# Grouped 3x3 convolution of the front stage: three fp32r products of a split image replaced by native fp32 in 32x32 array tiles, with one padded image per buffer and two buffers

**Trace summary.** The page is one execution under the profiler, slowest core; times in us unless marked ns, Lnnn a source line. Parts: engine busy times, 40 slices in busy tenths (PEclk is TensorE's granted clock), DMA queues, the critical chain, the costliest instruction groups (busy, mean ns, idle before and its releaser), DMA issues. The chain is left out here.

```text
span 4115.9 us, 63277 instructions
## 1 busy us (share of the span) xinstructions
PE 3426.1 (83%) x18320; PEld 2765.2 (67%) x18320; DVE 2330.5 (57%) x7949; ACT 1624.4 (39%) x2970; POOL 679.7 (17%) x616
## 2 busy tenths in 40 slices
PE   8999868888888888898898888889546633999999
PEld 6777656776776776676676677677334422788888
DVE  4555457656567667667666766755335541444444
ACT  2222145445355455355445445534224321333333
POOL 3444302022022022012202202101100023000000
PEclk9999989888889899899898998978656656999999
DMA  2323344233233223323323323322043322212221
GB/s 66 117 97 111 103 106 114 80 93 85 71 91 87 86 81 92 85 76 89 99 77 94 86 77 93 83 66 76 16 147 117 122 65 56 84 68 86 92 92 62
DMA packets 256135, 358.83 MB, mean 87 GB/s; under 512 B 42576, under 2 KB 205280, under 8 KB 251872
## 3 DMA queue, kind: packets, MB, share of 16 engines
q1 hardware_dynamic: 245472, 333.52, 27.5%
q0 software_dynamic: 10496, 23.61, 2.4%
HBM read 132.38 MB, written 88.28 MB: 54 GB/s over the span
## 5 line engine op out<-in xcount | busy, mean ns | idle before, releaser
L1223 DVE CUSTOM_DVE_ANT_0 a_gain<-a_ps_sc,a_gain 128x256 f32<-128x256 f32 x2048 | 771.5, 422 | 340.9 <-ACT a_gain L1017 210.9
L1507 PE MATMUL a_ps_sc<-a_k_st,a_q_st 128*128 128x256 f32 x4096 | 836.3, 339 | 133.8 <-DVE a_mx L1223 108.0
L1017 ACT ACTIVATE a_gain<-a_ps_sc 128x512 f32<-128x512 f32 x1024 | 599.9, 598 | 668.6 <-PE a_ps_sc L1507 560.3
L1507 PEld LDWEIGHTS a_ps_sc<-a_k_st,a_q_st 128*128 128x128 f32 x4096 | 639.8, 216 | 287.3 <-DVE a_mx L1223 174.3
L887 POOL DMA_INDIRECT a_xr<-xn_tok,a_pick_row x80 | 77.2, 965 | 1811.2 <-DVE a_pick_row L1264 1717.8
L424 PE MATMUL f_ps_conv<-f_pad_hi,f_w_hi 128*128 128x512 f32 x576 | 240.9, 418 | 3.9 <-DVE f_w_lo L389 3.9
L425 PE MATMUL f_ps_conv<-f_pad_lo,f_w_hi 128*128 128x512 f32 x576 | 235.9, 409 | 0.0
L426 PE MATMUL f_ps_conv<-f_pad_hi,f_w_lo 128*128 128x512 f32 x576 | 235.2, 408 | 0.0
L2517 DVE TENSOR_TENSOR s_act_f<-s_silu,s_ps_gu 128x512 f32<-128x512 f32 x128 | 88.1, 688 | 249.7 <-ACT s_silu L2461 249.7
L1599 PE MATMUL a_ps_w<-a_d_hi,a_hot 128*128 128x256 f32 (+1 forms) x640 | 228.7, 373 | 1.0 <-issue 1.0
L1574 PE MATMUL a_ps_w<-a_probT,a_v_tok 128*128 128x128 f32 (+1 forms) x1536 | 211.9, 297 | 0.4 <-ACT a_probT L1048 0.4
(11 more groups left out here) (270 smaller groups left out, 6921.2 us busy)
## 6 DMA issues: line engine op xcount, KB each, us to landing
a_q_st<-a_q_hi SPq DMA_DIRECT2D x256, 128.0 KB
a_q_st<-a_q_lo SPq DMA_DIRECT2D x256, 128.0 KB
f_xin<-x SPq DMA_DIRECT2D x32, 512.0 KB, 3.6
t_tok<-f_t_sb SPq DMA_DIRECT2D x16, 1024.0 KB, 6.4
xn_tok<-f_xn_sb SPq DMA_DIRECT2D x16, 1024.0 KB, 4.5
a_xn<-xn_tok SPq DMA_DIRECT2D x16, 1024.0 KB, 5.3
a_k_st<-a_ks_hi SPq DMA_DIRECT2D x512, 32.0 KB
a_k_st<-a_ks_lo SPq DMA_DIRECT2D x512, 32.0 KB
```

What stands on the lines that cost most here:

```text
L1017: act.activation(gain[:, u % 2].rearrange("p a s -> p (a s)"), ps_sc[:, u % 2, 1, :], ACT.Relu).then_inc(s_gain, 1)
L1223: ins = dve.tensor_tensor_reduce(gain[:, u % 2, j, :], ps_sc[:, u % 2, 0, HALF * j:HALF * j + HALF], gain[:, u % 2, j, :], 1.0, NEG, ALU.a ...
L1507: ins = pe.matmul(ps_sc[:, u % 2, part, HALF * j:HALF * j + HALF], q_st[:, s, P * i:P * i + P], k_st[:, s, j, HALF * part:HALF * part + HA ...
```

**Starting point.**

| what | value |
|---|---|
| measured time, median of 3 | 4107.42 us |
| profiled execution, span | 4115.9 us |
| PE busy in the span | 3426.1 us (83%) |
| first convolution matmul starts | 20.07 us |
| last convolution matmul starts | 493.70 us |
| store of the last normed tokens is issued | 508.81 us |
| engines busy, 200 to 300 us | PE 98.83, DVE 59.23, ACT 22.34, POOL 44.20 us |
| granted TensorE clock, 200 to 300 us | 1.00 |

**Task.**

```python
def conv(x, W, b):                  # 8 groups of 32 channels in, 32 out, 3x3, pad 1
    out = conv_general_dilated(x, W.reshape(256, 32, 3, 3), padding 1, feature_group_count=8)
    out = (out + b.reshape(-1)[None, :, None, None]).reshape(B, G, gout, L)
    return out.transpose(0, 1, 3, 2).reshape(B, G * gout, 32, 32)   # mixes channel and position in a group
x = x + conv(_gn(x), L0_conv_W, L0_conv_b)       # _gn: group norm, 32 groups of 8 channels
t = _to_tokens(x)                                # (B, 1024, 256)
t = t + attention(_ln_t(t), ...)
t = t + ffn(_ln_t(t), ...)
```

**Change tried.** The high and low parts and all work on them are gone. The normed image is written straight to one fp32 padded buffer, two of which alternate. Each tap is sixteen matmuls of a 32x32 weight block over 512 positions (32 rows by 16 columns), each at its own array tile: row tile `q` is the group within a half, column tile `j` the half and the left or right part of the image. The sum fills four PSUM banks, one for each `q`, which are all drained before the next image. The input is loaded a second time in the layout of the result; the bias is added there in place. The layer norm's last pass moves from VectorE to ScalarE, and image statistics are taken for both halves together.

```diff
-        w_all = sb("w_all", [P, HALVES, TAPS, P])
-        w_hi = sb("w_hi", [P, HALVES, TAPS, P], F32R)
-        w_lo = sb("w_lo", [P, HALVES, TAPS, P], F32R)
...
-        xin = sb("xin", [P, HALVES, T])
-        xres = sb("xres", [P, HALVES, T])
-        xnf = sb("xnf", [P, HALVES, T])
-        pad_hi = sb("pad_hi", [P, HALVES, PADW, PADW], F32R)
-        pad_lo = sb("pad_lo", [P, HALVES, PADW, PADW], F32R)
-        tT = sb("tT", [P, HALVES, T])
+        xin = sb("xin", [P, 2, HALVES, T])
+        xres = sb("xres", [P, 2, 4, CHUNK])
+        pad = sb("pad", [P, 2, HALVES, PADW, PADW])
+        tT = sb("tT", [P, 2, 4, CHUNK])
...
-        ps_conv = ctx.enter_context(nc.psum_tensor("f_ps_conv", [P, HALVES, T], F32))
+        ps_conv = ctx.enter_context(nc.psum_tensor("f_ps_conv", [P, 4, CHUNK], F32))
...
+        xr_v = x.rearrange("b (h q i) r w -> b h i q (r w)", h=HALVES, q=4)
...
+        def drive(eng, body, head, tail):
+            for b in range(head):
+                body(b, b // 2, b % 2)
+            with eng.Fori(head // 2, (B - tail) // 2) as k:
+                body(2 * k, k, 0)
+                body(2 * k + 1, k, 1)
+            for b in range(B - tail, B + 2):
+                body(b, b // 2, b % 2)
...
+            def load(b, k, s):
+                for h in range(HALVES):
+                    if later(k):
+                        sp.wait_ge(pad_ok, unit(b - 2, h) + 1)
+                    sp.dma_start(xin[:, s, h, :], x_v[bass.ds(b, 1), h].rearrange("a p f -> (a p) f")
+                                 ).then_inc(x_in[s][h], 16)
+            def load_residual(b, s, steady=True):
+                if later(b):
+                    sp.wait_ge(xres_in, 64 * b)
+                if steady:
+                    sp.wait_ge(tT_ok, 2 * b - 2)
+                for h in range(HALVES):
+                    for c in range(2):
+                        j = 32 * (2 * h + c)
+                        sp.dma_start(xres[j:j + 32, s, :, :],
+                                     xr_v[bass.ds(b, 1), h, :, :, CHUNK * c:CHUNK * c + CHUNK].rearrange("a i q f -> (a i) q f")
+                                     ).then_inc(xres_in, 16)
             def store(b):
                 sp.wait_ge(t_ok, 4 * b + 4)
...
+            def body(b, k, s):
+                if exists(b + 2 if isinstance(b, int) else b):
+                    load(b + 2, k + 1, s)
+                if exists(b - 1 if isinstance(b, int) else b):
                     store(b - 1)
-            load(1, 0)
-            body(0, B)
-            with sp.Fori(1, B - 2) as b:
...
+            def biased(b, s):
+                pool.wait_ge(xres_in, 64 * b + 64)
+                for a in range(2):
+                    at = xres[:, s, 2 * a:2 * a + 2, :].rearrange("p q (w o) -> p q w o", o=GOUT)
+                    pool.tensor_tensor(at, at, bias_t[:, 2 * a:2 * a + 2, None, :].broadcast_to([P, 2, WIDE, GOUT]), ALU.add
+                                       ).then_inc(xres_ok, 1)
...
-            def normalise(b, h):
-                n = unit(b, h)
-                act.wait_ge(shift_ok, n + 1)
-                if later(b):
-                    act.wait_ge(lo_ok, n - 1)
-                    act.wait_ge(hi_ok, n - 1)
-                act.activation(xnf[:, h, :], xin[:, h, :], ACT.Identity, bias=g_shift[:, h:h + 1],
-                               scale=g_rstd[:, h:h + 1]).then_inc(xnf_ok, 1)
-                act.wait_ge(xnf_ok, n + 1)
-                if later(b):
-                    act.wait_ge(conv_ok, n - 1)
+            def normalise(b, s, h):
+                act.wait_ge(shift_ok, b + 1)
+                if not isinstance(b, int) or b > 1:
+                    act.wait_ge(conv_ok, b - 1)
                 else:
-                    act.wait_ge(w_zero, 3)
-                act.activation(pad_hi[:, h, 1:HH + 1, 1:WW + 1],
-                               xnf[:, h, :].rearrange("p (i j) -> p i j", j=WW), ACT.Copy).then_inc(hi_ok, 1)
+                    act.wait_ge(pad_zero, 2)
+                act.activation(pad[:, s, h, 1:HH + 1, 1:WW + 1], xin[:, s, h, :].rearrange("p (i j) -> p i j", j=WW),
+                               ACT.Identity, bias=g_shift[:, h:h + 1], scale=g_rstd[:, h:h + 1]).then_inc(pad_ok, 1)
...
+                    for c in range(2):
+                        ins = act.activation(t_sb[:, 4 * c + r, :], ps_tok[:, r % 2, c, :], ACT.Copy)
+                    ins.then_inc(t_ok, 1)
...
+            def layer_out(b):
+                act.wait_ge(l_shift_ok, b + 1)
+                if later(b):
+                    act.wait_ge(xn_stored, 16 * b)
+                for i in range(TILES):
+                    ins = act.activation(xn_sb[:, i, :], t_sb[:, i, :], ACT.Identity, bias=l_shift[:, i:i + 1],
+                                         scale=l_rstd[:, i:i + 1])
+                ins.then_inc(xn_ok, 1)
+            def body(b, k, s):
+                known = isinstance(b, int)
+                if not known or exists(b + 1):
+                    normalise(b + 1, 1 - s, 0)
+                    normalise(b + 1, 1 - s, 1)
+                if not known or exists(b - 2):
+                    layer_out(b - 2)
+                if not known or exists(b - 1):
                     tokens(b - 1)
...
-            def low_part(b, h):
-                n = unit(b, h)
-                dve.wait_ge(hi_ok, n + 1)
-                dve.tensor_tensor(pad_lo[:, h, 1:HH + 1, 1:WW + 1],
-                                  xnf[:, h, :].rearrange("p (i j) -> p i j", j=WW),
-                                  pad_hi[:, h, 1:HH + 1, 1:WW + 1].bitcast(F32), ALU.subtract).then_inc(lo_ok, 1)
...
+            def turn(b, s):
+                dve.wait_ge(conv_ok, b + 1)
+                if not isinstance(b, int) or b > 1:
+                    dve.wait_ge(tok_ps, 4 * b - 4)
+                for q in range(4):
+                    ins = dve.transpose(tT[:, s, q, :].rearrange("p (w o) -> p w o", o=GOUT),
+                                        ps_conv[:, q, :].rearrange("p (i w) -> p w i", w=WIDE))
+                    if q % 2:
+                        ins.then_inc(turned, 1)
...
+            def body(b, k, s):
+                known = isinstance(b, int)
+                back, front, two = (exists(b - 1) if known else True, exists(b + 1) if known else True,
+                                    exists(b - 2) if known else True)
+                if back:
+                    turn(b - 1, 1 - s)
+                if front:
+                    up = k + s
+                    for h in range(HALVES):
+                        statistics(b + 1, up, 1 - s, h)
+                    deviations(b + 1)
+                if two:
+                    layer_stats(b - 2)
+                if front:
+                    variance(b + 1)
+                if two:
+                    layer_norm(b - 2)
...
+            def group_means(b):
+                pe.wait_ge(mv_ok, 2 * b + 2)
+                if later(b):
+                    pe.wait_ge(var_ok, b)
+                pe.matmul(ps_g[:, 0:HALVES], gavg[:, :], g_mv[:, :, 0], start=True, stop=True).then_inc(gmean, 1)
+            def group_variances(b):
+                pe.wait_ge(sq_ok, b + 1)
+                pe.matmul(ps_g[:, HALVES:2 * HALVES], gavg[:, :], g_sq[:, :], start=True, stop=True).then_inc(gvar, 1)
+            def conv(b, s, front):
+                pe.wait_ge(pad_ok, 2 * b + 2)
+                if later(b):
+                    pe.wait_ge(turned, 2 * b)
+                pe.sem_inc(conv_begun, 1)
                 for tap in range(TAPS):
-                    i, j = 16 * c + tap // 3, tap % 3
-                    hi = pad_hi[:, h, i:i + 16, j:j + WW]
-                    lo = pad_lo[:, h, i:i + 16, j:j + WW]
-                    pe.matmul(out, w_hi[:, h, tap, :], hi, start=(tap == 0), stop=False)
-                    pe.matmul(out, w_hi[:, h, tap, :], lo, start=False, stop=False)
-                    ins = pe.matmul(out, w_lo[:, h, tap, :], hi, start=False, stop=(tap == TAPS - 1))
-                if c == 1:
-                    ins.then_inc(conv_ok, 1)
-            def tokens(b):
+                    y, z = tap // 3, tap % 3
+                    for q in range(4):
+                        for j in range(4):
+                            h, c = j // 2, j % 2
+                            ins = pe.matmul(ps_conv[32 * j:32 * j + 32, q, :], w_all[32 * q:32 * q + 32, h, tap, :],
+                                            pad[32 * q:32 * q + 32, s, h, y:y + HH, WIDE * c + z:WIDE * c + z + WIDE],
+                                            start=(tap == 0), stop=(tap == TAPS - 1), tile_position=(32 * q, 32 * j))
+                    if front and tap == 3:
+                        group_means(b + 1)
+                    if front and tap == 5:
+                        group_variances(b + 1)
+                ins.then_inc(conv_ok, 1)
...
+            def tokens(b, s):
                 pe.wait_ge(tT_ok, 2 * b + 2)
                 for r in range(4):
```

(276 more changed lines are left out.)

41 lines of the change are left out of this document (8 added, 33 removed).

**Outcome.** Run time went down by 3.1%.

The changed kernel takes 3986.31 us (median of 4, 3968.11 to 4034.06), against 4104.22 us (median of 4) for the kernel before; the ratio is 0.9694 with a 95% interval of 0.9661 to 0.9727. One execution, of 4034 us, was slow behind the front: the ratio leaves it out, without it the median is 3980.40 us (a gain of 124 us in place of 118 us), and as it is the one that was traced, the front is judged by its own marks and not by the span.

A forecast was written before the change was run, and what follows sets the result against it. PE was taken to bound the front, the only stage changing; sixteen images falling from 29.6 to 17 us save 200 us, plus a few microseconds at the start, giving 3905 us, range 3845 to 4010 us.

The forecast's parts named there:

- PE bounded the front: Front, before the change: PE is the limit, about 29.6 us an image, 26 us of them 108 convolution matmuls.
- The convolution at 10 to 12 us: Front, PE: nine taps at 0.87 us cost 7.8 us side by side; imperfect overlap and 144 weight loads make 10 to 12.
- The other side, column tiles that do not overlap: Front, PE: a row group's four column tiles run serially, 35 us an image, kernel about 4190 us; chance of slower 0.10.
- About 15 us an image by PE alone, with the token transposes hidden under the drain of the banks: Front, PE: convolution plus 3.5 us draining four PSUM banks, token transposes falling under the drain; PE alone allows 15 us.
- 17 us an image: Front: period expected after the change, from several limits between 12 and 15 us with in-order queues between them.
- in-order queues: Front, between engines: queues linking the limits of 12 to 15 us, given as a reason to expect 17 us an image.
- GpSimd at about 12 us and DMA at about 13 us, close behind: Front: GpSimd has 9.7 us of additions and about 2.5 us small work; DMA moves 4 MB an image, about 13 us.
- A chain of about 14 us from the statistics to the next convolution, only partly hidden: Front: statistics, group matmuls, scales and normalisations before the next convolution take about 14 us, only partly hidden.
- A few microseconds at the start: Start of the front: a few microseconds gained because no weights are split.

**Why the prediction was right, and where a step of it failed.**

The kernel went from 4104.22 to 3986.31 us. The forecast was 3905 us with a range of 3845 to 4010 us and a chance of 0.88 for faster; direction and range held, and the gain of 118 us was 0.6 of the roughly 200 us forecast. Of the 82 us that are missing, 52 us are the period of an image, 21 us the tail behind the last convolution, and about 9 us lie behind the front. The main cause of the gain is that the sixteen 32x32 array tiles run side by side: the convolution of an image fell from about 26 us to 12 us, and with the same native fp32 convolution put on the full array, and all else of the change kept, it took 32.5 us, the image 35.2 us and the kernel 4238 us, slower than before the change. The rest of the change without the tiles would have lost.

- **PE bounded the front: right.** PE waited 2.3 us in 200 us of the front of before, and the front went with its work.
- **The convolution at 10 to 12 us: right, at the upper end.** The forecast took 0.87 us for a native fp32 matmul of 512 columns from four records of an attention line, and nine rounds of sixteen tiles with imperfect overlap. Measured for 144 matmuls are 11.5 to 12.8 us in six images of the changed kernel, 12.0 us on average. One after the other, at 0.87 us each, they would need an estimated 144 x 0.87 = 125 us, so the tiles bring a factor of 10.4 on average and of 10.9 in the quickest image. The Trainium skill, "TensorE: Matmul & The Clock Gate", section "Why this matters for your kernels", gives a measured speedup of 10.6 for sixteen 32x32 tiles at 512 columns; the trace agrees, with 10.4 to 10.9 in fp32.
- **The other side, column tiles that do not overlap: did not happen.** It would have needed 31 us of matmuls an image.
- **About 15 us an image by PE alone, with the token transposes hidden under the drain of the banks: the size was right, the overlap wrong.** The banks were drained 2.7 us after the convolution (3.5 us forecast), but the transposes need PSUM that ScalarE must empty, and the forecast looked at PE's and DVE's share and a short wait only. ScalarE's queue had the norm's last pass in front of the copies (4.04 us, moved there by this change, and behind a wait of 2.2 us), since one buffer of tokens was both read by that pass and written by the copies. PE waited 5.95 us an image for it. With two token buffers and the copies first, the period was 15.4 us, the front ended at 293 us in place of 387 us, and the kernel took 3890.65 us. That this is near the 3905 us forecast for the change itself is partly luck: over sixteen images its period was 15.1 us where 17 us was forecast, while its tail was 11 us longer than before the change and the stages behind the front took 3618 us against 3602 us, where the forecast had nothing for either. The Trainium skill, "TensorEngine Tiling (Array Packing)", section "PSUM Bottleneck", warns that tiling speeds up TensorE but not the evacuation of PSUM, which may become the bottleneck. The trace agrees that PE waits for an evacuation, 51.0 us of 200; here the copies themselves were short (four in 1.21 us), and their place in the queue cost the time.
- **17 us an image: the term that was mis-sized.** A lump of 2 us stood for "in-order queues" over limits of 12 to 15 us. In steady state the image took 21.7 us on average; over all sixteen it took 20.4 us, so that this term gave 148 us and not 200 us.
- **GpSimd at about 12 us and DMA at about 13 us, close behind: GpSimd sized rightly, DMA a little low, and neither set the period.** GpSimd's additions took 2.36 and 2.35 us, and all its work 12.0 us an image. DMA at 0.67 to 0.68 of 21.7 us is about 14.6 us an image. With the second load of the input cut to a thirty-second from the third image on, DMA's share fell from 0.68 to 0.47 and the front by 6 us; with two token buffers, and all of GpSimd's and DMA's work kept, the period fell to 15.4 us.
- **A chain of about 14 us from the statistics to the next convolution, only partly hidden: it was hidden.** In the trace of the changed kernel a padded image was ready at 192.9 us, and the convolution that reads it began at 201.9 us, when the token transposes before it were through.
- **A few microseconds at the start: wrong.** The first convolution matmul starts at 20.07 us before and at 20.14 us after. The split of the weights is gone, but PE now waits 9.15 us for the constants. Last among them is the bias, which no matmul reads and which takes sixteen small loads in place of eight.
- **The tail: missing from the sum.** From the last convolution to attention's first load it is 20.2 us before and 41.1 us after. The norm now lags two images, and each of the last passes waits for the store of the one before (8.2 and 7.6 us, below). That is 21 us given back, as much as a sixth of the 127 us by which the front is shorter.

The tail of the changed kernel in its timeline:

```profile
362.21 4.04 ACT L288 ACTIVATE f_xn_sb<-f_t_sb,f_l_shift,f_l_rstd 128x256 f32<-128x256 f32 x8 [8.21 <-DMA xn_tok<-f_xn_sb]
...
377.36 4.04 ACT L288 ACTIVATE f_xn_sb<-f_t_sb,f_l_shift,f_l_rstd 128x256 f32<-128x256 f32 x8 [7.63 <-DMA xn_tok<-f_xn_sb]
```

What stays open is how the tail divides: a second buffer for the normed tokens was not tried. Nor were the three fp32r products tried in array tiles, so that the gain is shown for tiles with native fp32 and not for the choice of native fp32. Nor is it settled why the untouched stages behind the front took 3602 us in the trace of before and 3612 to 3645 us in the five traces with a changed front. PE's busy time there grew with them (2952 us before, 2967 to 3001 us in the five) at a granted clock of 0.84 to 0.85 in place of 0.86, and VectorE's did not; what lowers the clock is not shown. The front is 127.4 us shorter, and the medians differ by 118 us.

**What to carry to other kernels.**

For grouped work with 32 channels in and out, tiles of the array at sixteen positions turned native fp32 from the slowest of three forms into the fastest: 12 us an image here, where three full-array fp32r products took 26 us and native fp32 on the full array 32.5 us. When PE's part shrinks to less than half, walk every queue once in its new order: find what each engine does ahead of the operation that frees PE's next buffer, and give that buffer a second copy before anything else is moved onto the engine. Count the tail as well as the period, since a deeper pipeline drains more slowly.

**What the runs showed of the hardware that was not expected.**

The wait for ScalarE (5.95 us an image, in which PE had nothing to run) costs more than its length. The granted clock in windows of 2 us of the changed kernel (columns: stretch, length, PE, PE weight load, DVE work on the convolution, clock, DMA share, GB/s):

```profile
180.00:182.00 2.00, 1.51 (x33) 0.55 (x34) 0.00 (x0) 0.61 0.00 0
182.00:184.00 2.00, 2.00 (x82) 1.21 (x66) 0.00 (x0) 1.00 0.83 281
...
186.00:188.00 2.00, 2.00 (x64) 0.60 (x37) 0.00 (x0) 1.00 1.05 259
...
192.00:194.00 2.00, 0.00 (x0) 0.00 (x0) 1.90 (x4) 1.00 1.09 344
194.00:196.00 2.00, 0.00 (x0) 0.00 (x0) 0.61 (x2) 0.81 1.05 426
196.00:198.00 2.00, 0.00 (x0) 0.00 (x0) 0.00 (x0) 0.50 0.20 80
...
202.00:204.00 2.00, 2.00 (x42) 0.68 (x51) 0.00 (x0) 0.50 0.09 31
```

From 196 us on the clock is 0.50 of full speed, the 1.2 GHz level, and the convolution that begins at 201.91 us begins at that level; the one before it began at 180.49 us in a window with a clock of 0.61. The first four taps of that earlier one take 185.49 - 180.49 = 5.0 us, and in the six images between 180 and 302 us they take 5.0 to 6.3 us, 5.6 us on average. With two token buffers, where the windows of 2 us from 153 to 169 us show a clock of 1.00 throughout, they take 161.06 - 156.59 = 4.5 us. So the lower clock adds about 1.1 us an image to the wait.

Tiles do not overlap without a loss. In windows with a clock of 1.00 two rounds of sixteen tiles take 188.15 - 185.80 = 2.35 us, so that one costs 1.18 us, where a full-array native fp32 matmul of 512 columns costs 0.87 us in attention and 32.5 / 36 = 0.90 us in the convolution on the full array: about a third more.
